# A graph layer on one core: another start for the first tiles, and four adjacency loads asked for one a step

## The chip, the core and the metric

The kernel runs on one core of a Trainium2 chip. The core has a matrix engine (TensorE, PE in the profile), VectorE (DVE), ScalarE (ACT), GpSimd (POOL) and SyncE (SP); each takes its instructions in the order in which the program lists them, and they wait for each other on semaphores. Data moves between the chip's memory and the on-chip buffer by DMA; here SP, ACT and POOL ask for transfers. The metric is the device time of one execution in microseconds.

## The reference

With 8192 nodes, 256 features and a 0/1 adjacency matrix of 8192 x 8192 32-bit integers:

```python
h = relu(layernorm(x))                 # rows of 256
a = adj.astype(float)                  # 8192 x 8192
x1 = a @ h / a.sum(axis=1)             # mean over the neighbours
out = x + concat([x1, h], 1) @ weight + bias
```

## The kernel before

The program multiplies by the weights first, so that each row of `h` gives a row `g = h W1`, which the adjacency matrix is multiplied with later, and a row `z = x + h W2`, which is stored to `out` and fetched again at the end.

**Stage one** (to about 112 us) runs over 32 tiles j of 256 rows (two halves u of 128). For each tile:
- VectorE takes the statistics (`norm_stats`, or `first_half` and `first_join` for tiles 0 to 3) and works out the scales of the norm (`norm_root`, `norm_square`, `norm_half`, `norm_last`; tiles 0 to 3 one by one, later tiles four at a time), with a square root on ScalarE in between (`sqrt_var`).
- ScalarE forms `h` (`relu`, L384), TensorE transposes it (`transpose_h`, L910, four products into `p_t`), ScalarE copies it out in 16 bits (`high_hT`, L391) and VectorE makes the rest that 16 bits lose (`low_hT`, L608).
- TensorE multiplies by the two halves of the weights (`weigh`, L922 and L927; i = 0 for g, i = 1 for z), twelve products each, into `acc_a` (even tiles) or `acc_b` (odd tiles). For tile 0 the products with the high part come first, because the weights must be scaled by a power of two and split (`largest_weight`, a product with `p_max`, `weight_scale`, `high_weight` at L395, `split_weight` at L634).
- ScalarE copies g out (`take_g`, L403), GpSimd forms three sums of blocks of it (`right_sums`, L302 to L305), ScalarE rounds them (`high_forms`, L410), and VectorE and GpSimd make the rests (`low_forms`, L621; `low_rest`, L295). These right-hand forms serve a product of 2x2 blocks with seven multiplications in stage two.
- VectorE makes z in place of x (`make_z`, L615), and SP stores it (`store_z`).

The buffers are few: `g` three deep, `h` three, `p_t` and the accumulators two. TensorE may write the accumulator of z of tile j only after tile j - 2 has been read (`weigh_z` waits for `z_done`).

**Stage two** runs over 32 pairs of row blocks p, four chunks c each: 4 MB of adjacency are loaded by GpSimd's DMA queue (`load`, four parts of 512 KB for each half y), VectorE transposes the blocks (L667, L671) and forms the left sums S1 to S4 (L679, L683, L687), and TensorE multiplies 56 times a chunk (L950). ScalarE copies the accumulators out (L464); GpSimd and VectorE join the parts and add z and the bias (L323).

The order of the work in stage one is written out by hand for the first six steps on each engine, and runs in a loop over steps s from there. On GpSimd the loop starts with s = 3: step s does `low_rest(s - 3)`, `right_sums(s - 1)`, and, in steps 26 to 29, one part of a load. The first load, `load(0, 0, 0)` with its four parts, stands in front of the loop. What it brings is first read in step 26 of VectorE's loop (`blocks(0, 0, 0, 0)`), to fill stage one's last steps.

At the start TensorE runs products that nobody uses (`constant_products`, L1022): 24 while the first rows of x arrive (`WARM`) and 12 while the weights are scaled (`FILL`). They read the identity matrix, so they wait for GpSimd's constants (`consts`).

Of the kernel before, what the change touches and what calls it, by code (L numbers as in the profile page):

```python
# [5 lines left out]
def graph_layer_kernel(nc: bass.Bass, x: bass.AP, adj: bass.AP, weight: bass.AP, bias: bass.AP, out: bass.AP):  # L6
# [31 lines left out]
    WARM, FILL = 24, 12  # L38
# [8 lines left out]
    LOAD_AT = 26  # L47
    FILL_AT = (26, 28)
# [18 lines left out]
    with ctx:  # L67
# [33 lines left out]
        spread = w_ring[:, 4 * F + P:4 * F + 2 * P]  # L101
        h_ring = ring[:, 1].rearrange("p s c -> p (s c)").bitcast(fp32)
# [8 lines left out]

        ident16 = ident.bitcast(fp16)
# [29 lines left out]
        consts = sem("consts")  # L142
        cstep = sem("cstep")
# [17 lines left out]
        z_done = sem("z_done")  # L161
        unscale_ready = sem("unscale_ready")
# [56 lines left out]
        def _(sp):  # L219
# [11 lines left out]
            def store_z(b):  # L231
                sp.wait_ge(z_done, 2 * b + 2)
                for g in (0, 2, 1, 3):
                    sp.dma_start(tiles_of(out, b, g), xb[b % XR][K * g:K * g + K].rearrange("p u e f -> p u (e f)"))\
                      .then_inc(z_sent[b], 16)
# [39 lines left out]
        def _(pool):  # L275
# [6 lines left out]

            step(pool.memset(ident[:, :], 0.0))
# [22 lines left out]

            def load_part(p, y, slot, q):
# [21 lines left out]
            load(0, 0, 0)  # L329
            for s in range(3, NQ + 1):  # L330
                if s + REST < LATE[0]:
                    low_rest(s + REST)
                right_sums(s + EVAC)
                if s == LOAD_AT:
# [32 lines left out]
        def _(act):  # L367
# [25 lines left out]
            def high_weight(i):  # L393
                act.wait_ge(wscale_ready, 1)
                nc.scalar.activation(w_half[:, 0, :, i], wsb[:, :, i], ACT.Copy, scale=wscale[:, 0:1]).then_inc(w_high, 1)  # L395

            def take_g(j):

                act.wait_ge(g_done, j + 1)
                if j >= GB:  # L400
# [4 lines left out]
                                     scale=DOWN / SCALE).then_inc(g_out, 1)  # L405

# [14 lines left out]
            high_weight(0)  # L421
            high_weight(1)
# [4 lines left out]
            relu(2)  # L427
            sqrt_var(3)
            take_g(1)
            high_hT(2)  # L430
            high_forms(0)
            relu(3)
            sqrt_var(4)
            take_g(2)
            high_hT(3)
            relu(4)
            high_forms(1)
            relu(5)
            high_hT(4)
            take_g(3)  # L440
# [54 lines left out]
        def _(dve):  # L495
# [135 lines left out]
            def split_weight(i):  # L631

                dve.wait_ge(w_high, i + 1)
# [100 lines left out]
            first_square(1)  # L734
            first_half(2, 0)
            first_half_root(1)
            back_scales()
            norm_last(1)
            first_half(2, 1)
            split_weight(0)  # L740
            first_join(2)
            split_weight(1)
            first_half(3, 0)
            norm_root(2)
            first_half(3, 1)
            first_square(2)
            low_hT(1)
            first_half_root(2)
            first_join(3)
            norm_last(2)  # L750
            norm_stats(4)
            norm_stats(5)
            norm_root(3)
            norm_stats(6)
            first_square(3)
            first_half_root(3)
            low_hT(2)
            norm_last(3)
# [4 lines left out]
            dve.wait_ge(unscale_ready, 1)  # L763
            dve.wait_ge(vstep, marks["back"])
            make_z(0)
# [4 lines left out]
            low_hT(3)  # L770
# [5 lines left out]
            make_z(2)  # L776
            norm_stats(10)
            low_hT(5)
            low_forms(1)
# [123 lines left out]
        def _(pe):  # L903
# [9 lines left out]
            def weigh(j, i, part):  # L913

                out, cols = p_gz[j % 2][:, i].rearrange("p (u f) -> p u f", u=2), slice(i * FO, i * FO + FO)
                if part == 0:
                    for a in range(2):
                        if a == 1:
                            pe.wait_ge(hT_ready, j + 1)
                        for u in range(2):  # L920
                            for c in range(FC):
# [16 lines left out]
            def weigh_z(j):  # L938

                after(pe, z_done, j - 1)  # L940
# [16 lines left out]
            def chunk(p, c):  # L957
# [23 lines left out]
                if isinstance(p, int) and p == 0 and first:  # L981
                    pe.wait_ge(g_out, NQ)
                    pe.wait_ge(z_done, NQ)
# [36 lines left out]
            def constant_products(n):  # L1020
                for i in range(n):
                    nc.tensor.matmul(acc_b[:, 0, 0:2 * P], ident16[:, 0:P], ident16, start=True, stop=True)  # L1022

            pe.wait_ge(consts, 1)
            constant_products(WARM)
# [4 lines left out]
            pe.wait_ge(w_high, 1)  # L1030
            pe.wait_ge(hT_high, 1)
            weigh(0, 0, 0)
            pe.wait_ge(w_high, 2)
# [16 lines left out]
            pe.wait_ge(z_done, NQ - 1)  # L1050
# [34 lines left out]
```

## Time and profile before

| | us |
|---|---|
| median of 3 runs | 901.4 |
| lowest and highest | 900.96, 903.52 |
| the profiled execution | 901.22 |
| its span, first to last instruction | 899.5 |
| TensorE busy | 891.9 (99%) |
| VectorE busy | 807.8 (90%) |
| GpSimd busy | 477.5 (53%) |
| ScalarE busy | 173.7 (19%) |

The busy share of TensorE is that of records whose ends are modelled; how dense it runs is seen from the number of products in a stretch. The shares are means over both stages: ScalarE and GpSimd are idle for most of stage two, not of stage one. "Idle before" in a timeline is the time that an engine stood still ahead of that instruction, and the name behind the arrow is what ended it.

### The profile page before, as it was taken

To read this page: it belongs to the slowest core of one execution; us is meant where nothing else is said; L and a number is where in the kernel's file an instruction comes from. 1 tells how busy PE (TensorE), PEld (TensorE's weight loads), DVE (VectorE), ACT (ScalarE), POOL (GpSimd) and SP (SyncE) were. 2 spreads that over 40 slices of the span, in tenths; PEclk is the share of its full clock that TensorE was granted. 3 is DMA by queue.
4 is the path that set the end of the run, shared out by engine and by line. 5 is a ranking of instruction groups with operands and counts; after the bars stand their busy time and mean duration, and the time that the engine had idled before them with its cause. 6 is when DMAs were issued, how large, how long until landed. Compare 5 with 4: busy or idle time off the path is not lost.

```text
span 899.5 us, 21060 instructions
## 1 busy us (share of the span) xinstructions
PE 891.9 (99%) x8102; PEld 792.5 (88%) x8102; DVE 807.8 (90%) x1060; ACT 173.7 (19%) x334; POOL 477.5 (53%) x607
## 2 busy tenths in 40 slices
PE   8999999999999999999999999999999999999998
PEld 6899988888888888888888888888888888888887
DVE  7999999888898898898889888889898888889997
ACT  6999810011111111100011111111100011111110
POOL 3799964455545444555454554454454545554431
PEclk9999999999999999999999999999999999999999
DMA  8964789999999999999999999999999999999941
GB/s 231 243 170 127 161 176 213 219 221 213 206 190 196 198 194 195 191 191 182 198 193 202 195 190 192 178 196 198 194 193 189 190 194 197 198 191 193 187 85 36
DMA packets 93848, 168.78 MB, mean 188 GB/s; under 512 B 10496, under 2 KB 12288, under 8 KB 93824
## 3 DMA queue, kind: packets, MB, share of 16 engines
q0 software_dynamic: 69632, 134.23, 82.2%
q1 hardware_dynamic: 23312, 33.58, 13.1%
q10 hardware_dynamic: 880, 0.66, 0.2%
q8 instruction: 14, 0.23, 0.1%
q14 instruction: 10, 0.08, 0.0%
HBM read 285.87 MB, written 16.78 MB: 336 GB/s over the span
## 4 chain that ended last, share of the span: by engine, by line
PE 84%; DVE 12%; DMA 2%; issue 1%; ACT 1%; POOL 0%; SPq 0%; POOLq 0%
PE acc_a L950 47%; PE acc_b L950 24%; PE acc_c L950 12%; DVE forms L621 3%; DVE ring L608 2%; DVE stage L615 2%; DVE acc_c L587 2%; DMA stage<-in_adj_dram 1%; PE acc_b L1022 1%; DVE ring L667 1%; DVE ring L671 1%; PE p_max L950 0%; DVE ring L679 0%; DMA out_dram<-stage 0%; ACT ring L384 0%
## 5 line engine op out<-in xcount | busy, mean ns | idle before, releaser
L950 PE MATMUL acc_a<-forms,ring 128*128 128x256 f16 x4064 | 484.7, 272 | 0.3 <-DVE ring L683 0.3
L950 PEld LDWEIGHTS acc_a<-forms,ring 128*128 128x128 f16 x4064 | 396.3, 98 | 48.6 <-DVE ring L683 0.6
L308 POOL DMA_DIRECT2D stage<-in_adj_dram x256 | 148.9, 584 | 232.9 <-DVE ring L671 210.6
L950 PE MATMUL acc_b<-forms,ring 128*128 128x257 f16 (+1 forms) x2048 | 266.2, 273 | 0.1
L950 PEld LDWEIGHTS acc_b<-forms,ring 128*128 128x128 f16 x2048 | 199.9, 98 | 24.8 <-DVE ring L679 0.6
L671 DVE STREAM_TRANSPOSE ring<-stage 128x1024 uint32<-128x1024 uint32 x128 | 155.9, 1218 | 36.5 <-PE acc_c L950 36.2
L464 ACT ACTIVATE work<-acc_a 128x512 f32<-128x512 f32 x64 | 38.1, 596 | 665.3 <-PE acc_a L950 665.3
L683 DVE TENSOR_TENSOR ring<-ring 128x2048 f16<-128x2048 f16 x128 | 158.8, 1241 | 4.3
L667 DVE STREAM_TRANSPOSE ring<-stage 128x1024 uint32<-128x1024 uint32 x128 | 158.4, 1237 | 1.5 <-DMA stage<-in_adj_dram 1.5
L950 PE MATMUL acc_c<-forms,ring 128*128 128x257 f16 x1024 | 133.7, 273 | 0.0
L323 POOL TENSOR_TENSOR work<-work,biasb 128x512 f32<-128x512 f32 x32 | 42.7, 1333 | 138.3 <-DMA work<-out_dram 138.3
L687 DVE TENSOR_TENSOR ring<-ring 128x1024 f16<-128x1024 f16 x128 | 108.3, 846 | 4.4
L950 PEld LDWEIGHTS acc_c<-forms,ring 128*128 128x128 f16 x1024 | 99.4, 97 | 13.2
L679 DVE TENSOR_TENSOR ring<-ring 128x1024 f16<-128x1024 f16 x128 | 93.4, 730 | 4.3
L207 POOL TENSOR_TENSOR work<-work 128x896 f32<-128x896 f32 x31 | 65.4, 2109 | 5.1 <-ACT work L464 4.8
L212 POOL TENSOR_TENSOR work<-work 128x256 f32<-128x256 f32 x31 | 40.8, 1316 | 2.4
L384 ACT ACTIVATE ring<-stage,work 128x256 f32<-128x256 f32 x64 | 34.8, 592 | 3.8 <-DVE work L564 3.7
L922 PE MATMUL acc_a<-ring 128*128 128x256 f16 x256 | 33.0, 273 | 0.7 <-DVE stage L615 0.5
L922 PE MATMUL acc_b<-ring 128*128 128x256 f16 x256 | 33.4, 273 | 0.1
L302 POOL TENSOR_TENSOR work<-work 128x256 f32<-128x256 f32 x32 | 24.8, 776 | 15.7 <-ACT work L403 15.6
L714 DVE SCALAR_TENSOR_TENSOR work<-work,rdeg 128x256 f32<-128x256 f32 x62 | 27.4, 483 | 4.0
L410 ACT ACTIVATE forms<-work 128x896 f16<-128x896 f32 x32 | 30.3, 947 | 2.8 <-POOL work L305 2.7
(84 smaller groups left out, 543.9 us busy)
## 6 DMA issues: line engine op xcount, KB each, us to landing
stage<-in_adj_dram POOLq DMA_DIRECT2D x256, 512.0 KB, 9.0
out_dram<-stage SPq DMA_DIRECT2D x64, 128.0 KB, 2.3
work<-out_dram SPq DMA_DIRECT2D x128, 64.0 KB, 3.1
out_dram<-work SPq DMA_DIRECT2D x124, 64.0 KB, 1.7
stage<-in_x_dram SPq DMA_DIRECT2D x60, 128.0 KB, 3.2
stage<-in_x_dram ACTq DMA_DIRECT2D x4, 64.0 KB, 3.0
stage<-in_x_dram SPq DMA_DIRECT2D x4, 64.0 KB, 2.9
ring<-in_L_gnn_weight_dram SPq DMA_DIRECT2D x2, 128.0 KB, 3.3
```

The costliest lines, as they stand in the source:

```text
L207: step(1, eng.tensor_tensor(pc[:, :, 0:H], pc[:, :, 0:H], pc[:, :, H:2 * H], ALU.add))
L212: step(5, eng.tensor_tensor(cb[:, 1:4:2], cb[:, 4:6], pc[:, M5:M5 + 1, 0:H].broadcast_to([P, 2, H]), ALU.subtract))
L308: pool.dma_start(stage[K * q:K * q + K, slot], adj_v[p, y, q]).then_inc(staged[slot], 16)
L323: pool.tensor_tensor(zt[:, :, :], zt[:, :, :], biasb[:, :].rearrange("p (a f) -> p a f", a=1).broadcast_to([P, 2, FO]), ALU.add)\
L464: nc.scalar.activation(dst, src, ACT.Copy).then_inc(evac, 1)
L667: nc.vector.transpose(ring_u[:, b, A11:A12 + 1], stage_u[:, slot, 0, :, :, w:w + CW])\
L671: nc.vector.transpose(ring_u[:, b, A21:A22 + 1], stage_u[:, slot, 1, :, :, w:w + CW])\
L679: nc.vector.tensor_tensor(ring[:, b, S1], ring[:, b, A21], ring[:, b, A22], ALU.add)\
L683: nc.vector.tensor_tensor(ring[:, b, S3:S2 + 1:S2 - S3], ring[:, b, A11:S1 + 1:S1 - A11], ring[:, b, A21:A11 + 1:A11 - A21], ALU.subtract) ...
L687: nc.vector.tensor_tensor(ring[:, b, S4], ring[:, b, A12], ring[:, b, S2], ALU.subtract)\
L922: nc.tensor.matmul(out[:, u], hT[:, j % 2, a, u, c, :], wparts[:, 0, c, cols], start=(u == 0 and c == 0 and a == 0), stop=False, skip_grou ...
L950: last = nc.tensor.matmul(acc[to], ring_e[:, b, left, w, :, e], forms[:, 2 * (8 * y + w0 + w) + e, right, 0:width], start=(fresh and c == ...
```

## The change

Two things are done together.

The first tiles: the products of the warm-up read a tile of ones that GpSimd fills first of all (`tile_ready`), so they don't wait for the constants, and there are 29 of them, not 24. The first half of the weights is rounded in two pieces (c = 0 and c = 1), and the first products of tile 0 go by c, each c waiting for its piece. z of tile 0 is no longer made by VectorE: ScalarE copies the scaled product out (`copy_z`) and GpSimd adds it to x (`add_z`); the counts of `z_done` are one lower for it. TensorE runs g of tile 1 ahead of the last products of tile 0 and the transposes of tile 2 ahead of z of tile 1. The orders of ScalarE and VectorE for tiles 0 to 5 are rearranged.

The loads: `load(0, 0, 0)` leaves its place in front of GpSimd's loop. Its four parts are asked for at the end of steps 5, 6, 7 and 8, one in each.

```diff
-    WARM, FILL = 24, 12
+    WARM, FILL = 29, 12
+    FIRST_AT = (5, 6, 7, 8)
...
             def store_z(b):
-                sp.wait_ge(z_done, 2 * b + 2)
+                if b == 0:
+                    sp.wait_ge(z_added, 1)
+                sp.wait_ge(z_done, 2 * b + 1)
...
+            pool.memset(forms[:, 0, 0, 0:2 * P], 1.0).then_inc(tile_ready, 1)
             step(pool.memset(ident[:, :], 0.0))
...
+            def add_z(j):
+
+                pool.wait_ge(z_copied, j + 1)
+                z = xb[j // 2 % XR][:, :, j % 2]
+                pool.tensor_tensor(z, z_copy, z, ALU.add).then_inc(z_added, 1)
...
             for j in range(2):
                 right_sums(j)
-            load(0, 0, 0)
+            add_z(0)
             for s in range(3, NQ + 1):
                 if s + REST < LATE[0]:
                     low_rest(s + REST)
                 right_sums(s + EVAC)
+                if s in FIRST_AT:
+                    load_part(0, 0, 0, FIRST_AT.index(s))
...
+            def copy_z(j):
+
+                act.wait_ge(gz_done, j + 1)
+                act.wait_ge(unscale_ready, 1)
+                nc.scalar.activation(z_copy, p_gz[j % 2][:, 1].rearrange("p (u f) -> p u f", u=2), ACT.Copy,
+                                     scale=unscale[:, 0:1]).then_inc(z_copied, 1)
...
-            high_weight(0)
-            high_weight(1)
+            high_weight(0, slice(0, 1))
+            high_weight(0, slice(1, 2))
+            high_weight(1, slice(0, FC))
             relu(1)
             sqrt_var(2)
             high_hT(1)
             take_g(0)
             relu(2)
+            take_g(1)
             sqrt_var(3)
-            take_g(1)
             high_hT(2)
-            high_forms(0)
+            copy_z(0)
             relu(3)
-            sqrt_var(4)
             take_g(2)
             high_hT(3)
+            sqrt_var(4)
+            high_forms(0)
             relu(4)
-            high_forms(1)
             relu(5)
             high_hT(4)
+            high_forms(1)
             take_g(3)
             high_hT(5)
             high_forms(2)
...
             first_square(1)
+            back_scales()
+            first_half_root(1)
+            norm_last(1)
             first_half(2, 0)
-            first_half_root(1)
-            back_scales()
-            norm_last(1)
             first_half(2, 1)
+            first_join(2)
             split_weight(0)
-            first_join(2)
+            norm_root(2)
             split_weight(1)
-            first_half(3, 0)
-            norm_root(2)
-            first_half(3, 1)
             first_square(2)
             low_hT(1)
             first_half_root(2)
+            first_half(3, 0)
+            norm_last(2)
+            first_half(3, 1)
+            norm_stats(4)
             first_join(3)
-            norm_last(2)
-            norm_stats(4)
             norm_stats(5)
             norm_root(3)
+            first_square(3)
+            low_hT(2)
+            first_half_root(3)
+            norm_last(3)
             norm_stats(6)
-            first_square(3)
-            first_half_root(3)
-            low_hT(2)
-            norm_last(3)
             norm_stats(7)
             sum_parts(4)
             square_parts(4)
             join_parts(4)
-            dve.wait_ge(unscale_ready, 1)
-            dve.wait_ge(vstep, marks["back"])
-            make_z(0)
+            low_hT(3)
             norm_root(4)
             norm_square(4)
             norm_half(4)
             norm_last(4)
-            low_hT(3)
+            dve.wait_ge(unscale_ready, 1)
+            dve.wait_ge(vstep, marks["back"])
             make_z(1)
             norm_stats(8)
             low_forms(0)
             norm_stats(9)
             low_hT(4)
             make_z(2)
+            low_forms(1)
+            low_hT(5)
             norm_stats(10)
-            low_hT(5)
-            low_forms(1)
             make_z(3)
...
             def weigh_z(j):
 
-                after(pe, z_done, j - 1)
+                if j == 2:
+                    pe.wait_ge(z_copied, 1)
+                after(pe, z_done, j - 2)
...
-                        for u in range(2):
-                            for c in range(FC):
+                        for c in range(FC):
+                            if j == 0 and i == 0 and a == 0:
+                                pe.wait_ge(w_high, c + 1)
+                            for u in range(2):
                                 nc.tensor.matmul(out[:, u], hT[:, j % 2, a, u, c, :], wparts[:, 0, c, cols],
...
+            pe.wait_ge(tile_ready, 1)
+            constant_products(WARM)
             pe.wait_ge(consts, 1)
-            constant_products(WARM)
             transpose_h(0)
...
             weigh(0, 0, 1)
+            weigh_g(1)
             pe.wait_ge(w_ready_z, 1)
             weigh(0, 1, 1)
-            for j in range(1, 4):
+            transpose_h(2)
+            weigh_z(1)
+            for j in range(2, 4):
                 weigh_g(j)
                 transpose_h(j + 1)
                 weigh_z(j)
```

## Rows read from the trace of the kernel before

**Rows 1.** Stretches: length, busy us (count) by engine, clock, DMA share, GB/s.

```profile
20.00:25.00 5.00, 4.54 (x42) 4.15 (x43) 4.49 (x15) 4.71 (x10) 4.83 (x7) 1.00 1.07 181
...
50.00:60.00 10.00, 10.00 (x94) 9.07 (x93) 9.86 (x28) 9.62 (x19) 9.45 (x15) 1.00 0.63 173
```

**Rows 2.** Timeline, TensorE: start, us, engine, line, instruction, count, idle before.

```profile
2.51 5.30 PE L1022 MATMUL acc_b<-work 128*128 128x256 f16 x24 [2.51 <-POOL forms L289]
7.61 1.02 PE L910 MATMUL p_t<-work,ring 128*128 128x128 f32 x4
...
10.38 1.92 PE L922 MATMUL acc_a<-ring 128*128 128x256 f16 x16 [0.22 <-ACT ring L395]
...
20.46 1.05 PE L922 MATMUL acc_a<-ring 128*128 128x256 f16 x8 [0.51 <-DVE stage L615]
...
27.94 0.66 PE L910 MATMUL p_t<-work,ring 128*128 128x128 f32 x4
...
34.25 0.66 PE L910 MATMUL p_t<-work,ring 128*128 128x128 f32 x4
...
49.66 0.60 PE L910 MATMUL p_t<-work,ring 128*128 128x128 f32 x4
...
120.45 1.05 PE L950 MATMUL acc_a<-forms,ring 128*128 128x256 f16 x8 [0.29 <-DVE ring L683]
...
137.98 1.91 PE L950 MATMUL acc_a<-forms,ring 128*128 128x256 f16 x16
```

**Rows 3.** Timeline, VectorE.

```profile
8.88 0.29 DVE L641 TENSOR_REDUCE wtop<-p_max 128x1 f32<-128x128 f32 x1 [0.57 <-PE p_max L1028]
...
19.65 0.75 DVE L615 SCALAR_TENSOR_TENSOR stage<-acc_a,unscale,stage 128x512 f32<-128x512 f32 x1
...
23.09 0.55 DVE L621 TENSOR_TENSOR forms<-work,forms 128x384 f16<-128x384 f32 x1
...
27.24 1.31 DVE L621 TENSOR_TENSOR forms<-work,forms 128x384 f16<-128x384 f32 x1
...
133.50 1.25 DVE L667 STREAM_TRANSPOSE ring<-stage 128x1024 uint32<-128x1024 uint32 x1 [1.48 <-DMA stage<-in_adj_dram]
```

**Rows 4.** Timeline, ScalarE.

```profile
6.24 1.09 ACT L384 ACTIVATE ring<-stage,work 128x256 f32<-128x256 f32 x2 [0.95 <-DVE work L564]
...
9.60 1.34 ACT L395 ACTIVATE ring<-ring,wscale 128x512 f16<-128x512 f32 x2
...
18.15 1.09 ACT L384 ACTIVATE ring<-stage,work 128x256 f32<-128x256 f32 x2
...
21.29 1.09 ACT L384 ACTIVATE ring<-stage,work 128x256 f32<-128x256 f32 x2 [0.29 <-DVE work L564]
...
26.81 1.08 ACT L384 ACTIVATE ring<-stage,work 128x256 f32<-128x256 f32 x2
...
43.19 0.96 ACT L410 ACTIVATE forms<-work 128x896 f16<-128x896 f32 x1
...
47.19 1.07 ACT L384 ACTIVATE ring<-stage,work 128x256 f32<-128x256 f32 x2
```

**Rows 5.** Timeline, GpSimd.

```profile
0.87 0.20 POOL L283 MEMSET work<- 128x128 f32 x1 [0.29 <-POOLq L1073]
...
18.40 2.46 POOL L308 DMA_DIRECT2D stage<-in_adj_dram  x4
...
27.01 1.12 POOL L295 TENSOR_TENSOR forms<-work,forms 128x512 f16<-128x512 f32 x1
...
29.30 0.73 POOL L302 TENSOR_TENSOR work<-work 128x256 f32<-128x256 f32 x1 [1.17 <-ACT work L403]
...
42.70 0.46 POOL L305 TENSOR_TENSOR work<-work 128x128 f32<-128x128 f32 x1
...
118.65 4.58 POOL L308 DMA_DIRECT2D stage<-in_adj_dram  x8
...
133.07 1.09 POOL L323 TENSOR_TENSOR work<-work,biasb 128x512 f32<-128x512 f32 x1 [0.91 <-DMA work<-out_dram]
```

More of the change, by code:

```diff
@@ L101, in graph_layer_kernel @@
         spread = w_ring[:, 4 * F + P:4 * F + 2 * P]
+        z_copy = w_ring[:, 6 * F:8 * F].rearrange("p (u f) -> p u f", u=2)
         h_ring = ring[:, 1].rearrange("p s c -> p (s c)").bitcast(fp32)
@@ L110, in graph_layer_kernel @@
         ident = work[:, 8 * GB * H + 8 * NQ:8 * GB * H + 8 * NQ + P]
-        ident16 = ident.bitcast(fp16)
         pc = work[:, 0:7 * 257].rearrange("p (s f) -> p s f", s=7)
@@ L142, in graph_layer_kernel @@
         consts = sem("consts")
+        tile_ready = sem("tile_ready")
         cstep = sem("cstep")
@@ L161, in graph_layer_kernel @@
         z_done = sem("z_done")
+        z_copied = sem("z_copied")
+        z_added = sem("z_added")
         unscale_ready = sem("unscale_ready")
@@ L391, in high_hT, with high_weight @@
                 nc.scalar.activation(hT[:, j % 2, 0], p_t[j % 2][:, :, :, :], ACT.Copy).then_inc(hT_high, 1)
-            def high_weight(i):
+            def high_weight(i, c):
                 act.wait_ge(wscale_ready, 1)
-                nc.scalar.activation(w_half[:, 0, :, i], wsb[:, :, i], ACT.Copy, scale=wscale[:, 0:1]).then_inc(w_high, 1)
+                nc.scalar.activation(w_half[:, 0, c, i], wsb[:, c, i], ACT.Copy, scale=wscale[:, 0:1]).then_inc(w_high, 1)
             def take_g(j):
@@ L631, in split_weight @@
             def split_weight(i):
-                dve.wait_ge(w_high, i + 1)
+                dve.wait_ge(w_high, i + 2)
                 nc.vector.scalar_tensor_tensor(out=w_half[:, 1, :, i], in0=wsb[:, :, i], scalar=wscale[:, 0:1],
@@ L982, in chunk @@
                     pe.wait_ge(g_out, NQ)
-                    pe.wait_ge(z_done, NQ)
+                    pe.wait_ge(z_done, NQ - 1)
                 pe.wait_ge(s1_ready, n + 1)
@@ L1021, in constant_products @@
                 for i in range(n):
-                    nc.tensor.matmul(acc_b[:, 0, 0:2 * P], ident16[:, 0:P], ident16, start=True, stop=True)
+                    nc.tensor.matmul(acc_b[:, 0, 0:2 * P], forms[:, 0, 0, 0:P], forms[:, 0, 0, 0:2 * P],
+                                     start=True, stop=True)
+            pe.wait_ge(tile_ready, 1)
+            constant_products(WARM)
             pe.wait_ge(consts, 1)
-            constant_products(WARM)
             transpose_h(0)
@@ L1029, in _ @@
             constant_products(FILL)
-            pe.wait_ge(w_high, 1)
             pe.wait_ge(hT_high, 1)
             weigh(0, 0, 0)
-            pe.wait_ge(w_high, 2)
+            pe.wait_ge(w_high, 3)
             weigh(0, 1, 0)
@@ L1049, in _ @@
             pe.wait_ge(g_out, NQ - 1)
-            pe.wait_ge(z_done, NQ - 1)
+            pe.wait_ge(z_done, NQ - 2)
             for c in range(CHUNKS):
```

## The prediction

> **What bounds the kernel now.** I read the page, then the table of stretches, then the timelines engine by engine from the start to 140 us. From about 34 us TensorE issues without a hole: 94 matmuls fall into 10 us [rows 1], and the one printed wait of stage two's start is 0.29 us at 120.45 [rows 2]. The work of TensorE is fixed, so the whole time is: when its dense run begins, plus what is lost later. Before that run there are the warm-up products, 24 in 5.30 us, 0.22 us each, where a product of this size in the dense run takes 0.11 (10 us by 94): the lower of the two clock levels, 1.2 GHz. After it come small holes until the transposes of tile 8 at 34.25. Call those transposes T8, those of tile 6 T6 (27.94) [rows 2]. They are the anchors: T6 starts 0.05 us behind the end of relu(6), T8 waits for relu(8) (34.25 - 27.94 is 0.2 us more than two tiles of 3.06), and everything after T8 is dense. A gain at tile 0 is worth only what of it is still there at T6 and T8.
>
> The other engines are hardly freer: in 50 to 60 us VectorE is busy 9.86 of 10 us, ScalarE 9.62, GpSimd 9.45 [rows 1]. At the end of stage one VectorE decides: the product at 120.45 waits for its sum S2/S3 [rows 2]. And the load that follows, asked for by GpSimd at 118.65, is waited for by VectorE for 1.48 us until 133.50; behind two transposes and two sums of VectorE, some 4.4 us by the like ones (estimate), TensorE takes the product of S2 and S3 at 137.98, with almost nothing to spare [rows 2, 3, 5].
>
> **The change, part by part.**
>
> *Warm-up on a tile of its own.* One more memset of 128x256 f16 comes first on GpSimd; the memset of the same bytes takes 0.20 us from 0.87 [rows 5], so TensorE starts near 1.15 instead of 2.51. 29 products at 0.22 us end near 7.5 (earlier if the clock rises under way), where 24 end at 7.81 today; relu(0) ends at 7.33 [rows 4], so tile 0's transposes start about 0.2 us earlier, and at the higher level they take 0.66 (as T6) in place of 1.02 us [rows 2]. The wait of VectorE for the maximum's product, 0.57 us at 8.88 [rows 3], goes. Gain here: 0.5 to 0.6 us on VectorE, the same on the weights.
>
> *The first weight half in two pieces.* The two copies take 1.34 us from 9.60, and the first product waits for the first whole one until 10.38 [rows 2, 4]. With halves and the 0.55 us from above it can start near 9.6. Price: one more ScalarE instruction, about 0.2 us, before relu(1).
>
> *z of tile 0 off VectorE.* VectorE loses one instruction of 0.75 us (0.67 to the next start), and the 0.51 us that TensorE waits for it at 20.46 goes [rows 2, 3]. ScalarE gets a copy of 0.6 us, GpSimd an add of 1.09 us (same shape as the bias add at 133.07), before its low_rest(0) [rows 5]; GpSimd then waits for high_forms(0), so it hides there. For tiles 2 and 3 the relaxed waits cost nothing: z_copied comes some 2 us before it is asked for.
>
> *The new orders.* I walked the queues with the durations of the trace and 0.05 us from one engine to the next (estimates). relu(1), relu(2) and relu(3) come 0.75, 0.6 and 0.45 us earlier; relu(3) starts at 17.7 in place of 18.15 [rows 4]. The gain shrinks because dependent small VectorE operations now stand closer together, with nothing between them, and low_hT(1) and low_hT(2) are waited for (some 0.15 and 0.3 us). Then comes the step on which I put most: low_hT(3) now stands ahead of norm_root(4). It needs relu(3), T3 and the ScalarE copy, about 20.1, so VectorE idles 0.3 us, and the norms of tiles 4 to 7 end later: relu(4) starts near 21.7, not 21.29 [rows 4]. From relu(4) to relu(6) ScalarE has the same seven instructions in another order, 5.5 us (21.29 to 26.81) with 0.3 us idle today. So relu(6) starts at 26.8 to 26.9 again, and T6 is at 27.95 again. Nearly all that was won has gone into holes of TensorE before T6. What remains: VectorE, less one z, comes to the norms of tiles 8 to 11 about 0.5 us earlier, so T8 follows its predecessor without the 0.2 us hole. TensorE is then **0.2 us earlier** from T8 on. Bounds of this part: the wait at 8.88, the z and VectorE's idle time in 20 to 25 us would be 0.57 + 0.67 + 0.51 [rows 1, 3], **1.75 us** won; on the other side stand relu(4)'s 0.4 us.
>
> *The four loads one a step.* Together they take 2.46 us of GpSimd at 18.40 [rows 5], time that today is hidden by the wait for take_g(2). In steps 5 to 8 each costs about 0.6 us behind that step's right_sums. The first falls into idle time (1.17 us before the sums at 29.30 today [rows 5]); the other three, 1.8 us, stand in a queue with hardly a hole (9.45 of 10 us [rows 1]), less the 0.5 us by which ScalarE hands over earlier. So GpSimd is some 1.2 us late from step 9. Behind it: t_ready, and for that ScalarE, which today starts high_forms 0.03 us after GpSimd's last sum (42.70 + 0.46 to 43.19) [rows 4, 5], and behind that relu. relu(13) ends at 48.26, TensorE wants it at 49.66 [rows 2, 4]: 1.4 us of cover. 1.2 us late just fits. Without that cover it would cost TensorE its 1.2 us. GpSimd can pay it back only in the few holes it has. What the loads bring is needed first in step 26, so their landing later costs nothing; and for the relief of the DMA engines until then I give nothing, since VectorE, which reads x, is hardly ever idle [rows 1].
>
> A rule bears on both additions to GpSimd. The row: VectorE's low_forms of tile 0 takes 0.55 us, that of tile 1, started 0.2 us behind a GpSimd low_rest of 1.12 us, takes 1.31 [rows 3, 5]. The Trainium skill, SBUF — State Buffer, section "Who interferes with whom", says that a VectorE instruction with two SBUF inputs and a GpSimd instruction that reads SBUF shut each other out, whoever came first. By that rule, which the row agrees with, the new add would cost VectorE up to 0.76 us if it met such an operation; in my walk it meets statistics, with one input, so I take zero.
>
> *End of stage one.* TensorE's 0.2 us is worth having only if VectorE and the load at 118.65 move too. VectorE has 0.5 us in hand near 33 us and gives some back to GpSimd's lateness. I take 0.2.
>
> **The sum.** The profiled execution took 901.22 us (span 899.5), 0.18 below the median of 901.4. 901.22 - 0.2 = **901.0 us**, no change that can be measured: a measurement of this kernel tells about 0.3%, 2.7 us, from nothing.
>
> **The rivals.**
>
> (a) *The early gain survives.* If low_hT(3) isn't late, relu(4) starts before 21.29, T6 moves forward by up to 0.8 us, and VectorE carries 0.9 to 1.75 us to the end. For it: VectorE does lose 0.67 us of work and 0.57 of waiting [rows 3]. Against it: ScalarE, with one more copy, and the chain norm, relu, transposes, copy. 899.5 to 900.3 us. Chance 0.24.
>
> (b) *Slower by GpSimd's queue.* If the lateness from the three loads passes the 1.4 us of cover at tile 13, TensorE stalls for the rest, and if GpSimd has not caught up by 118.65, the load there is late by all of it, one to one, with no slack at 137.98 [rows 2]. At the most 1.8 us and VectorE's 0.4 from relu(4): 901.6 to 903.2 us. For it: GpSimd's 9.45 of 10 us [rows 1]. Against: the 1.4 us, and that VectorE's own lateness leaves the ports to GpSimd. Chance 0.20.
>
> (c) *The clock.* TensorE's early holes grow (0.9 us before tile 4's transposes, by the walk) and it falls back to 1.2 GHz: 28 products a tile at 0.22 in place of 0.11 us cost 3 us a tile. In the trace holes of 0.46 us in all in 20 to 25 us did not do it [rows 1]. 904 us or more. Chance 0.03.
>
> (d) *It doesn't do what it says:* the spread changes nothing because the DMA engines weren't in anyone's way. That is in the forecast.
>
> **How the numbers follow.** Forecast (900.4 to 901.6) 0.53, (a) 0.24, (b) 0.20, (c) 0.03. Faster by over 0.3% needs less than 898.7, below the end of (a), so several of my bounds wrong: 0.03. Slower by over 0.3%, above 904.1: (c) and a little of (b), 0.04. The rest, 0.93, is within 0.3%. The range holds the forecast and most of both rivals: 899.4 to 902.8 us.
>
> **What would show it.** Right: relu(3) near 17.7 and relu(4) near 21.7; T6 near 27.9; T8 near 34.05; GpSimd 0.6 us late at the sum that starts at 42.70 today, and 1.2 a step later; the hole at 120.45 still there. Wrong: T6 before 27.3 (then (a)), a hole of TensorE between 45 and 60 us or VectorE's wait at 133.5 longer than 1.5 us with products delayed behind it (then (b)), products of 0.22 us after 10 us (then (c)).

## The result, and the profile after

The changed kernel takes **902.8 us** (median; 901.66 to 906.65), the kernel before in the same sitting 900.88: a ratio of 1.0024 [1.0016, 1.0032], 1.9 us more. The profiled execution took 902.81 us (span 901.1) against 901.22 (899.5), so the trace holds 1.6 us of it.

The first place to look is VectorE, from 37 us to the end of stage one. The timeline after (`low_hT` is L631 here, `make_z` L638, `low_forms` L644):

```profile
37.03 0.69 DVE L631 TENSOR_TENSOR ring<-p_t,ring 128x512 f16<-128x512 f32 x1 [0.26 <-ACT ring L405]
...
38.30 1.46 DVE L644 TENSOR_TENSOR forms<-work,forms 128x384 f16<-128x384 f32 x1
39.69 0.74 DVE L638 SCALAR_TENSOR_TENSOR stage<-acc_b,unscale,stage 128x512 f32<-128x512 f32 x1
...
42.40 1.00 DVE L644 TENSOR_TENSOR forms<-work,forms 128x384 f16<-128x384 f32 x1
...
45.79 1.16 DVE L644 TENSOR_TENSOR forms<-work,forms 128x512 f16<-128x512 f32 x1
46.87 0.74 DVE L638 SCALAR_TENSOR_TENSOR stage<-acc_b,unscale,stage 128x512 f32<-128x512 f32 x1
...
95.63 0.69 DVE L631 TENSOR_TENSOR ring<-p_t,ring 128x512 f16<-128x512 f32 x1 [0.38 <-ACT ring L405]
...
135.10 1.25 DVE L690 STREAM_TRANSPOSE ring<-stage 128x1024 uint32<-128x1024 uint32 x1 [1.61 <-DMA stage<-in_adj_dram]
```

The same rows of the kernel before (L608, L615, L621), which the prediction doesn't use:

```profile
37.01 0.69 DVE L608 TENSOR_TENSOR ring<-p_t,ring 128x512 f16<-128x512 f32 x1 [0.26 <-ACT ring L391]
...
38.28 0.85 DVE L621 TENSOR_TENSOR forms<-work,forms 128x384 f16<-128x384 f32 x1
39.05 0.74 DVE L615 SCALAR_TENSOR_TENSOR stage<-acc_b,unscale,stage 128x512 f32<-128x512 f32 x1
...
41.76 0.55 DVE L621 TENSOR_TENSOR forms<-work,forms 128x384 f16<-128x384 f32 x1
...
44.78 0.68 DVE L621 TENSOR_TENSOR forms<-work,forms 128x512 f16<-128x512 f32 x1
45.37 0.74 DVE L615 SCALAR_TENSOR_TENSOR stage<-acc_b,unscale,stage 128x512 f32<-128x512 f32 x1
...
94.18 0.69 DVE L608 TENSOR_TENSOR ring<-p_t,ring 128x512 f16<-128x512 f32 x1 [0.38 <-ACT ring L391]
```

At 37 us the two kernels are level (0.02 apart): whatever the new first tiles do is over by then. At the `make_z` behind the three `low_forms` of tiles 4 to 6 VectorE is 1.50 us late (46.87 - 45.37), and it stays so to 95.63 (+1.45). Those three make it, without any wait of VectorE: 1.46 + 1.00 + 1.16 = 3.62 us where they took 0.85 + 0.55 + 0.68 = 2.08. Their growth, 1.54 us, covers VectorE's whole loss.

GpSimd's timeline after, where the loads are L320, `low_rest` L301, and the sums L308 to L311:

```profile
32.01 0.74 POOL L320 DMA_DIRECT2D stage<-in_adj_dram  x1
...
34.78 0.73 POOL L308 TENSOR_TENSOR work<-work 128x256 f32<-128x256 f32 x1 [0.88 <-ACT work L417]
...
36.91 0.60 POOL L320 DMA_DIRECT2D stage<-in_adj_dram  x1
37.52 1.15 POOL L301 TENSOR_TENSOR forms<-work,forms 128x512 f16<-128x512 f32 x1
38.61 0.73 POOL L308 TENSOR_TENSOR work<-work 128x256 f32<-128x256 f32 x1
...
43.79 0.46 POOL L311 TENSOR_TENSOR work<-work 128x128 f32<-128x128 f32 x1
...
96.16 0.74 POOL L308 TENSOR_TENSOR work<-work 128x256 f32<-128x256 f32 x1 [0.73 <-ACT work L417]
```

Between 34.78 and 96.16 GpSimd waits for nobody. Before, its queue was as full, from 34.75 to 94.71:

```profile
34.75 0.73 POOL L302 TENSOR_TENSOR work<-work 128x256 f32<-128x256 f32 x1 [1.11 <-ACT work L403]
...
94.71 0.73 POOL L302 TENSOR_TENSOR work<-work 128x256 f32<-128x256 f32 x1 [0.72 <-ACT work L403]
```

The first load, at 32.01, takes 0.23 of the 1.11 us that GpSimd idled; the other three have nowhere to hide. The sum that ended at 43.16 before ([rows 5], 42.70) now ends at 44.25, and ScalarE, which needs it, waits (`relu` is L398, `high_forms` L431):

```profile
18.25 1.09 ACT L398 ACTIVATE ring<-stage,work 128x256 f32<-128x256 f32 x2 [0.50 <-DVE work L587]
...
22.30 2.08 ACT L398 ACTIVATE ring<-stage,work 128x256 f32<-128x256 f32 x4 [0.59 <-DVE work L587]
...
40.65 0.95 ACT L431 ACTIVATE forms<-work 128x896 f16<-128x896 f32 x1 [0.20 <-POOL work L311]
...
44.28 0.95 ACT L431 ACTIVATE forms<-work 128x896 f16<-128x896 f32 x1 [0.20 <-POOL work L311]
...
47.83 0.95 ACT L431 ACTIVATE forms<-work 128x896 f16<-128x896 f32 x1 [0.20 <-POOL work L311]
```

TensorE, to be laid beside [rows 2] (L932 are the transposes, L946 the products with the weights, L976 those of stage two, L1048 the warm-up):

```profile
1.24 5.27 PE L1048 MATMUL acc_b<-forms 128*128 128x256 f16 x29 [1.24 <-POOL forms L288]
7.97 0.63 PE L932 MATMUL p_t<-work,ring 128*128 128x128 f32 x4 [1.46 <-ACT ring L398]
...
28.54 0.65 PE L932 MATMUL p_t<-work,ring 128*128 128x128 f32 x4
...
34.71 0.60 PE L932 MATMUL p_t<-work,ring 128*128 128x128 f32 x4
...
50.46 0.60 PE L932 MATMUL p_t<-work,ring 128*128 128x128 f32 x4
...
55.02 0.61 PE L946 MATMUL acc_b<-ring 128*128 128x256 f16 x4 [0.47 <-DVE ring L631]
...
121.91 1.05 PE L976 MATMUL acc_a<-forms,ring 128*128 128x256 f16 x8 [0.31 <-DVE ring L706]
...
139.44 1.91 PE L976 MATMUL acc_a<-forms,ring 128*128 128x256 f16 x16
```

T6, T8 and T13 (the transposes of tiles 6, 8 and 13) are 0.60, 0.46 and 0.80 us late. Then comes a hole of 0.47 us at 55.02 that was not there, in which TensorE waits for VectorE's `low_hT`, and from there on it is 1.46 us: 121.91 for 120.45, 139.44 for 137.98.

### The profile page after: what moved, and what is told of

Its sections match the earlier page's. It is cut to its first block, busy times and chain, and to the rows that moved or that the text cites. A ratio compares the mean times of both kernels' runs of the same rounds, so it can differ in the third digit from the quotient of the medians.

```text
span 901.1 us, 21076 instructions
## 1 busy us (share of the span) xinstructions
PE 892.3 (99%) x8107; PEld 791.9 (88%) x8107; DVE 809.3 (90%) x1059; ACT 174.5 (19%) x336; POOL 478.0 (53%) x609
## 4 chain that ended last, share of the span: by engine, by line
PE 84%; DVE 10%; POOL 3%; DMA 2%; issue 1%; ACT 1%; ACTq 0%; POOLq 0%; DVEq 0%
PE acc_a L976 47%; PE acc_b L976 24%; PE acc_c L976 12%; DVE forms L644 2%; DVE ring L631 2%; DVE acc_c L610 2%; DVE stage L638 2%; DMA stage<-in_adj_dram 1%; POOL work L308 1%; POOL work L310 1%; ACT ring L398 1%; POOL stage L320 0%; DVE ring L690 0%; POOL work L311 0%; PE p_max L976 0%
## 5 line engine op out<-in xcount | busy, mean ns | idle before, releaser
L976 PE MATMUL acc_a<-forms,ring 128*128 128x256 f16 x4064 | 484.7, 272 | 0.3 <-DVE ring L706 0.3
L976 PEld LDWEIGHTS acc_a<-forms,ring 128*128 128x128 f16 x4064 | 396.3, 98 | 48.6 <-DVE ring L706 0.6
L320 POOL DMA_DIRECT2D stage<-in_adj_dram x256 | 148.6, 582 | 234.4 <-DVE ring L694 212.2
L976 PE MATMUL acc_b<-forms,ring 128*128 128x257 f16 (+1 forms) x2048 | 266.2, 273 | 0.2 <-DVE ring L702 0.2
L976 PEld LDWEIGHTS acc_b<-forms,ring 128*128 128x128 f16 x2048 | 199.9, 98 | 24.9 <-DVE ring L702 0.7
L976 PE MATMUL acc_c<-forms,ring 128*128 128x257 f16 x1024 | 133.7, 273 | 0.0
L976 PEld LDWEIGHTS acc_c<-forms,ring 128*128 128x128 f16 x1024 | 99.4, 97 | 13.2
L398 ACT ACTIVATE ring<-stage,work 128x256 f32<-128x256 f32 x64 | 34.7, 592 | 4.3 <-DVE work L587 4.3
L946 PE MATMUL acc_b<-ring 128*128 128x256 f16 x256 | 33.8, 273 | 1.0 <-DVE ring L631 0.5
L946 PE MATMUL acc_a<-ring 128*128 128x256 f16 x256 | 33.1, 273 | 0.1
L308 POOL TENSOR_TENSOR work<-work 128x256 f32<-128x256 f32 x32 | 25.1, 786 | 13.6 <-ACT work L417 13.5
L644 DVE TENSOR_TENSOR forms<-work,forms 128x512 f16<-128x512 f32 (+2 forms) x32 | 31.0, 969 | 0.0
L431 ACT ACTIVATE forms<-work 128x896 f16<-128x896 f32 x32 | 30.3, 947 | 3.4 <-POOL work L311 3.3
```

Of the source, the lines that this page charges most:

```text
L320: pool.dma_start(stage[K * q:K * q + K, slot], adj_v[p, y, q]).then_inc(staged[slot], 16)
L398: last = nc.scalar.activation(hf[:, j % HB, u], xb[b % XR][:, u, e], ACT.Relu, bias=nb[:, j, u:u + 1], scale=rs[:, j, u:u + 1])
L644: nc.vector.tensor_tensor(forms[:, j, 0:d, H:2 * H], gt[:, j % GB, 1:d + 1], forms[:, j, 0:d, 0:H], ALU.subtract).then_inc(form_ready, 1)
L946: nc.tensor.matmul(out[:, u], hT[:, j % 2, a, u, c, :], wparts[:, 0, c, cols], start=(u == 0 and c == 0 and a == 0), stop=False, skip_grou ...
L976: last = nc.tensor.matmul(acc[to], ring_e[:, b, left, w, :, e], forms[:, 2 * (8 * y + w0 + w) + e, right, 0:width], start=(fresh and c == ...
```

## The experiments

Each ran against the kernel before in the same sitting. For the whole set one table tells where time went. "T0" is the end of tile 0's transposes; "to 37" is from there to VectorE's `low_hT` that waits 0.26 us for ScalarE (37.03 above); "to 95" from there to the one that waits 0.38 us (95.63). The last column is the sum of all 32 `low_forms`, grouped by line.

| kernel | median us | ratio to before | T0 | to 37 | to 95 | low_forms |
|---|---|---|---|---|---|---|
| before | 900.4 to 900.9 | | 8.63 | 28.38 | 57.17 | 29.7 |
| after | 902.80 | 1.0024 [1.0016, 1.0032] | 8.60 | 28.43 | 58.60 | 31.0 |
| e1 tiles only | 900.73 | 1.0001 [0.9992, 1.0010] | 8.48 | 28.46 | 57.17 | 29.5 |
| e2 loads only | 902.11 | 1.0015 [1.0006, 1.0024] | 7.99 | 28.37 | 58.60 | 31.1 |
| e3 memsets, no spread | 902.33 | 1.0019 [1.0010, 1.0028] | 8.55 | 28.39 | 59.02 | 30.7 |
| e4 tiles, norms first | 900.25 | 0.9998 [0.9989, 1.0007] | 8.28 | 28.16 | 57.15 | 29.4 |
| e5 = e2, forms later | 902.29 | 1.0019 [1.0010, 1.0028] | 7.78 | 28.39 | 58.85 | 29.6 |
| e6 forms later alone | 901.37 | 1.0010 [1.0001, 1.0019] | 8.00 | 28.38 | 57.95 | 29.3 |
| e7 warm-up as before | 900.35 | 0.9999 [0.9990, 1.0008] | 8.96 | 28.14 | 57.14 | 29.3 |
| e8 loads in idle steps | 900.56 | 1.0001 [0.9992, 1.0010] | 8.05 | 28.49 | 57.18 | 29.5 |
| e9 = e2, forms 4, 6 later | 902.27 | 1.0022 [1.0013, 1.0031] | 7.95 | 28.41 | 58.93 | 30.8 |
| e10 forms 4, 6 later alone | 900.53 | 0.9998 [0.9989, 1.0007] | 8.70 | 28.38 | 57.04 | 28.9 |
| e11 one load in step 15 | 900.98 | 1.0009 [1.0000, 1.0018] | 7.87 | 28.71 | 57.60 | 30.0 |
| e12 = e4, loads in idle steps | 901.99 | 1.0015 [1.0006, 1.0024] | 8.53 | 29.47 | 57.16 | 30.7 |
| e13 = e12, a memset for a load | 901.17 | 1.0004 [0.9995, 1.0013] | 8.98 | 28.51 | 57.17 | 29.7 |
| e14 loads ahead of the sums | 902.23 | 1.0018 [1.0009, 1.0027] | 8.02 | 28.64 | 58.14 | 30.7 |

**Which half of the change, and the queue or the transfers?** One half at a time, then the loads' queue time without moving a load:

e1, against the change:

```diff
 add_z(0)
+load(0, 0, 0)
...
-if s in FIRST_AT:
-    load_part(0, 0, 0, FIRST_AT.index(s))
```

e2, against the kernel before:

```diff
-load(0, 0, 0)
...
+if s in (5, 6, 7, 8):
+    load_part(0, 0, 0, s - 5)
```

e3, against the kernel before, at the same place:

```diff
+if s in (5, 6, 7, 8):
+    pool.memset(w_ring[:, 8 * F:8 * F + 640], 0.0)
```

> The changed kernel with its four loads asked for together again, behind add_z(0) and ahead of GpSimd's loop, where the trace after shows 2.4 us of idle time. Theory Q (the three loads that fall into a full GpSimd queue cost the time): 0 to +0.4 us against before; T8 may be 0.4 us late as in the changed kernel, but VectorE is where it is before at 37 us. Theory T (the new start of the tiles costs the time, since T6 is 0.6 us late): +1.4 to +1.9 us, as the whole change. Theory D (the transfers, in 32 to 48 us beside the x loads and z stores, cost the time): 0 us.

> The kernel before with nothing changed but the four loads, one at the end of each of steps 5 to 8. Theory Q: +1.2 to +1.9 us; GpSimd's sums of step 8 start 1 us or more later than before, and VectorE is 1 to 1.5 us late by 50 us. Theory T: 0 us, within 0.3. Theory D: +1.2 to +1.9 us as well, so this run does not part Q from D.

> The kernel before with its four loads together as they were, and in each of steps 5 to 8, where the change has a load, a memset on GpSimd of 128x640 f32 in free space that nobody reads: about 0.6 us of GpSimd's time and no transfer. It computes the same. Theory Q: +1.0 to +1.9 us, VectorE late by 1 us or more at 50 us. Theory D: 0 us, within 0.3, since no transfer moves. Theory T: 0 us.

The tiles alone are no change; the loads alone give 1.3 us of the 1.9 by medians, with intervals that overlap, and "to 95" the same 58.60 as the change. Four memsets of 0.63 us, with the loads together as before, lose as much (902.33, 59.02): it is GpSimd's instruction time in full steps, not when the data travel.

VectorE doesn't pay in the same rows in both. In e2 the `low_forms` of tile 4 is kept out as in the change:

```profile
37.63 1.47 DVE L622 TENSOR_TENSOR forms<-work,forms 128x384 f16<-128x384 f32 x1
```

In e3, with a memset ahead of `low_rest` in place of the load, it starts as far behind `low_rest` (0.81 us, 0.78 in e2) and gets in; the sum of GpSimd is held up instead, and the lateness comes back to VectorE through ScalarE, as a wait that neither e2 nor the kernel before has:

```profile
37.40 1.12 POOL L295 TENSOR_TENSOR forms<-work,forms 128x512 f16<-128x512 f32 x1
38.48 1.05 POOL L302 TENSOR_TENSOR work<-work 128x256 f32<-128x256 f32 x1
```

```profile
38.21 0.73 DVE L623 TENSOR_TENSOR forms<-work,forms 128x384 f16<-128x384 f32 x1
...
50.45 0.69 DVE L610 TENSOR_TENSOR ring<-p_t,ring 128x512 f16<-128x512 f32 x1 [0.43 <-ACT ring L393]
```

The three rows of tiles 4 to 6 sum to 2.87 us there, 0.79 above before, and the loss to 95 us is 1.85. So where GpSimd's queue is full, being let in doesn't save VectorE the time.

**The late relu(4).** The prediction put most on `low_hT(3)` ahead of `norm_root(4)`. Here, against e1, the norms come first again, on VectorE and with their square root on ScalarE:

```diff
+sqrt_var(4)
 high_hT(3)
-sqrt_var(4)
...
+norm_root(4) ... norm_last(4)
 low_hT(3)
-norm_root(4) ... norm_last(4)
```

> As e1_tiles_only, and VectorE works out the norms of tiles 4 to 7 ahead of low_hT(3), as the kernel before does, ScalarE's square root for them standing ahead of high_hT(3). If the step on which the prediction put most is right, relu(4) starts 0.4 to 0.5 us earlier than in e1_tiles_only and T6 by 0.3 to 0.6 us. The time: theory Q -0.5 to +0.2 us against before, since the end of stage one hangs on VectorE and not on T6; theory T -0.5 to -1.0 us against e1_tiles_only.

relu(4) starts at 21.71 (22.20 in e1; 0.20 of the difference is T0), and "to 37" falls by 0.30. The median is half a microsecond below e1's, which the intervals don't separate: a real step in the trace, worth nothing that can be measured.

**The warm-up.** e7 is e4 with 24 warm-up products that wait for the constants again:

```diff
-WARM, FILL = 29, 12
+WARM, FILL = 24, 12
...
 pe.wait_ge(tile_ready, 1)
-constant_products(WARM)
 pe.wait_ge(consts, 1)
+constant_products(WARM)
```

> As e4_tiles_norms_first, with 24 warm-up products that wait for the constants, as the kernel before has it. In the three traces with the early warm-up VectorE gets its first x at 4.1 to 4.4 us, in the three without at 3.9. If the early products do that: 3.9 us here and T0 0.2 to 0.4 us earlier than in e4_tiles_norms_first, the time 0.2 to 0.4 us less. If the landing is chance: anything from 3.8 to 4.4 us. If the early warm-up is worth what the prediction gave it (0.5 us at the weights): the first products of the weights start 0.3 to 0.5 us later than in e4_tiles_norms_first, at 10.2 to 10.5, and the time is 0.3 us more.

No difference by medians (900.35). Its transposes of tile 0 take 1.04 us, as before ([rows 2], 1.02), where those behind the early warm-up take 0.63 in all eight traces that have it. But the late warm-up doesn't always give the lower level: with the start of the kernel before, e3 shows 0.94, and e2, e5, e6, e9 and e10 show 0.64 to 0.66. e2:

```profile
7.33 0.66 PE L911 MATMUL p_t<-work,ring 128*128 128x128 f32 x4 [0.15 <-ACT ring L385]
```

And in the change these transposes began no earlier (7.97, before 7.61), since x had not landed.

**Is spreading itself bad?** The change with one load ahead of the loop and one each at the end of steps 3, 4 and 5, where GpSimd waits for ScalarE (e8); then the last of these in step 15 (e11, `FIRST_AT = (3, 4, 15)`):

```diff
-FIRST_AT = (5, 6, 7, 8)
+FIRST_AT = (3, 4, 5)
...
+load_part(0, 0, 0, 0)
...
-    load_part(0, 0, 0, FIRST_AT.index(s))
+    load_part(0, 0, 0, 1 + FIRST_AT.index(s))
```

> The changed kernel with the four loads still one a step, but earlier: one ahead of GpSimd's loop and one at the end of each of steps 3, 4 and 5, in or just ahead of the idle times of GpSimd that the trace after shows (2.4, 0.9 and 0.9 us). Theory Q (what counts is that the loads stand where GpSimd has no time to spare): 0 to +0.4 us against before, VectorE at its sums of 41 us no later than in e1_tiles_only by over 0.3 us. Theory S (asking for the loads one by one is itself what costs, wherever): +1.2 us or more.

> The first tiles of the change, three loads where GpSimd idles (one ahead of the loop, one each at the end of steps 3 and 4), and the fourth at the end of step 15, far behind the steps of the change, where all engines are full. Theory Q (any 0.6 us of GpSimd's queue in a full step moves every engine by as much and is not paid back): 0.5 to 0.6 us above the run with all four in idle steps (900.56), VectorE's sums at the end of stage one later by that. Rival (it is the neighbourhood of steps 5 to 8, still close to the ramp, that is special; later there is slack): no difference, 900.5 +- 0.2.

In idle steps the spread costs nothing. One load in step 15 costs 0.42 us in "to 95" (0.22 more in "to 37" lies ahead of that load and is not its doing): a little less than expected, and again in VectorE's row. The medians differ by 0.42 as well, which the intervals don't separate. e11, tile 15:

```profile
71.28 1.09 DVE L645 TENSOR_TENSOR forms<-work,forms 128x512 f16<-128x512 f32 x1
```

In e8 it is

```profile
71.22 0.67 DVE L645 TENSOR_TENSOR forms<-work,forms 128x512 f16<-128x512 f32 x1
```

So steps 5 to 8 are not special; a full step far behind them behaves alike, and at 94 us the 0.42 is still there.

**Being shut out, or being late?** GpSimd's lateness could reach VectorE in two ways: by the rows that grow, or through ScalarE, which waits for the sums. `low_forms` was moved behind the next `make_z`, with the loads (e5, e9) and without (e6, e10):

```diff
 make_z(s + EVAC)
+if s in (8, 9, 10):
+    low_forms(s - 4)
...
-low_forms(s + REST)
+if s not in (7, 8, 9):
+    low_forms(s + REST)
```

That is e5 and e6; in e9 and e10 it is steps 8 and 10 and not 7 and 9, so that tile 5's stays in place.

> As e2_loads_only, and VectorE's low_forms of tiles 4, 5 and 6, three rows that are 0.45 to 0.6 us longer there than before, stand one instruction later, behind the next step's make_z. GpSimd's queue is as late as in e2_loads_only. Theory P (VectorE loses the time because the late GpSimd instructions now run when low_forms wants its two inputs): most of it comes back, since by the trace of e2_loads_only the GpSimd sums in the way end 0.3, 0.1 and 0 us after the new starts: 0 to +0.6 us against before, and the three rows together 0.9 us shorter. Theory W (VectorE and TensorE lose it because ScalarE waits for GpSimd's sums): +1.2 to +1.6 us against before, as e2_loads_only.

> The control for e5_loads_forms_later: the kernel before with only that move of low_forms, its loads together as they were. Both theories: within 0.4 us of before. Theory P, more closely: the row of tile 4 may lose its 0.3 us of blocking, 0 to -0.3 us; it may be as much worse if another tile's row meets a sum.

> The kernel before with the four loads one a step in steps 5 to 8, and low_forms of tiles 4 and 6 put behind the next step's make_z on VectorE; that of tile 5, which fills VectorE's wait for the square root, stays. Theory P (the loads cost because they push GpSimd's sums under low_forms, which then runs 1.0 to 1.5 us instead of 0.55 to 0.85): with two of the three rows taken out of the way only tile 5's 0.45 us is left, so at most 0.6 us above its control without the loads. Theory W (GpSimd's lateness itself passes on, through ScalarE, which waits for the sums, to relu and from there to all): 1.2 to 1.5 us above its control, though low_forms of tiles 4 and 6 are short again.

> The control: the kernel before with its loads together, and low_forms of tiles 4 and 6 behind the next step's make_z. Both theories: within 0.3 us of the kernel before; if the move costs more by itself, only the difference of the two runs counts.

In e5 the rows are short again (0.81, 0.55, 0.70; 0.72, 0.96 and 0.78 in e6), and the loads still cost 0.92 us over the control e6. VectorE stands still instead, for a square root that ScalarE comes to late (0.66 us in e6):

```profile
41.94 0.21 DVE L539 RECIPROCAL acc_c<-work 128x8 f32<-128x8 f32 x1 [0.98 <-ACT work L376]
```

The control lost 0.9 us by itself, because `low_forms(5)` no longer filled that wait, so e9 and e10 left it there. The control is clean now (900.53), and the loads cost 1.74 us: more than either theory had. `low_forms(5)` grew to 1.67 us (0.55 in e10), and three later ones by 0.2 to 0.3 each. Moving a row out of the way lets another one meet GpSimd or brings the lateness through ScalarE; neither move got the loads' time back in full.

**Idle time is not free either.** e12 puts the two best pieces together, e4 and the loads of e8 (both diffs stand above):

> The first tiles of the change with the norms of group 4 ahead of low_hT(3) (as in the run at 900.25) and the loads one each ahead of the loop and at the end of steps 3, 4 and 5. If spreading the loads over idle steps is worth anything by itself beside four together in idle time: 899.7 to 900.1 us. If only queue time in full steps counts (Q): the same as 900.25 within 0.3 us, and no kernel of this family is faster than before by what can be measured.

It is 901.99, though each piece alone was level. "To 95" is 57.16, untouched; what the trace shows of the loss up to there lies before 37 us. VectorE, tile 1:

```profile
26.20 1.81 DVE L645 TENSOR_TENSOR forms<-work,forms 128x384 f16<-128x384 f32 x1
```

The same row in e4:

```profile
25.96 0.76 DVE L643 TENSOR_TENSOR forms<-work,forms 128x384 f16<-128x384 f32 x1
```

GpSimd around it, in e12:

```profile
25.16 0.60 POOL L320 DMA_DIRECT2D stage<-in_adj_dram  x1
25.77 1.14 POOL L301 TENSOR_TENSOR forms<-work,forms 128x512 f16<-128x512 f32 x1
26.86 0.74 POOL L308 TENSOR_TENSOR work<-work 128x256 f32<-128x256 f32 x1
```

and ScalarE, which waits for what VectorE does next:

```profile
32.02 0.30 ACT L390 ACTIVATE work<-spread_v,eps 128x8 f32<-128x8 f32 x1 [1.56 <-DVE spread_v L556]
```

GpSimd has 1.37 us of idle time ahead of the sums of tile 5 (35.74), so its lateness is paid back at once. Yet VectorE loses 1.05 us in this one row and 0.27 in that of tile 2 (0.82 for 0.55), together 1.32; "to 37" is 1.31 longer than e4's. `low_forms` ends 0.41 us behind the second GpSimd operation (28.01 and 27.60): it was kept out for two in a row. In the change it was the same at 38.30 (39.76, and the sum at 38.61 ends at 39.34). So it was in e2 (37.63) and in e9 (41.06). In every other row of these traces in which `low_forms` starts during a `low_rest`, it gets in ahead of GpSimd's next operation. The difference in the rows: where it is kept out twice, `low_rest` stands directly behind the asking for a load. Two kernels were made for that. In e13 the load of step 3 is asked for ahead of the loop, and a memset of the same length holds its place in time; e14 is the change with each load ahead of its step's `right_sums`:

e13, against e12:

```diff
 load_part(0, 0, 0, 0)
+load_part(0, 0, 0, 1)
...
+if s == 3:
+    pool.memset(w_ring[:, 8 * F:8 * F + 640], 0.0)
-if s in FIRST_AT:
+if s in FIRST_AT[1:]:
     load_part(0, 0, 0, 1 + FIRST_AT.index(s))
```

e14, against the change:

```diff
+if s in FIRST_AT:
+    load_part(0, 0, 0, FIRST_AT.index(s))
 right_sums(s + EVAC)
-if s in FIRST_AT:
-    load_part(0, 0, 0, FIRST_AT.index(s))
```

> The kernel of the run at 901.99 (norms first, loads ahead of the loop and in steps 3, 4 and 5) with the load of step 3 asked for ahead of the loop, where GpSimd idles, and a memset of 128x640 f32 (0.63 us, as long as a load's 0.60) in its place, so that all GpSimd work behind it keeps its place in time. Theory H (the instruction ahead matters: where low_rest stands directly behind the asking for a load, VectorE's low_forms is kept out of the buffer for low_rest and the sum behind it, 1.81 us; behind another instruction it gets in between them): low_forms of tile 1 runs 1.1 to 1.3 us, VectorE is 0.5 to 0.7 us earlier than there, 901.3 us or less. Rival (the place in time alone decides): 1.8 us again and 902.0.

> The change with each of its four loads between low_rest and right_sums of its step and not behind right_sums. GpSimd's work is the same, and it is as late as in the change; but VectorE finds GpSimd asking for a load, not reading the buffer, right behind low_rest. If the cost is GpSimd's lateness alone, passed on through ScalarE: 902.6 to 903.0 as in the change, with waits of VectorE for ScalarE in place of the long low_forms. If it is mostly VectorE being shut out: low_forms of tiles 4 to 6 sum to 2.1 to 2.6 us (3.62 in the change, 2.08 before) and the time is 901.0 to 901.8.

e13, VectorE, tile 1:

```profile
26.67 1.09 DVE L648 TENSOR_TENSOR forms<-work,forms 128x384 f16<-128x384 f32 x1
```

and GpSimd:

```profile
25.62 0.63 POOL L349 MEMSET ring<- 128x640 f32 x1
26.21 1.13 POOL L301 TENSOR_TENSOR forms<-work,forms 128x512 f16<-128x512 f32 x1
27.29 1.05 POOL L308 TENSOR_TENSOR work<-work 128x256 f32<-128x256 f32 x1
```

VectorE now gets in behind `low_rest` (27.76, 0.42 after its end), and it is the sum of GpSimd that is held up (1.05). 1.09 us for 1.81, and 901.17 for 901.99 (the intervals overlap): with e3 that makes four rows with a memset ahead of `low_rest`, all let in, and four with a load there, all kept out twice. It is the load just ahead that matters for the row, and in e12, where GpSimd has idle time behind it, the row is most of the loss. e14 came out between its two theories (902.23). One row, tile 4, VectorE:

```profile
37.92 1.48 DVE L644 TENSOR_TENSOR forms<-work,forms 128x384 f16<-128x384 f32 x1
```

beside GpSimd's

```profile
37.62 0.60 POOL L320 DMA_DIRECT2D stage<-in_adj_dram  x1
38.23 0.74 POOL L308 TENSOR_TENSOR work<-work 128x256 f32<-128x256 f32 x1
```

`low_forms` starts while GpSimd does nothing but ask for a load, and still ends 0.43 us behind the sum after it. The three rows sum to 3.16 us, 1.08 above before; VectorE's loss from its wait at 36.66 to the `make_z` behind `low_forms(6)` at 46.02 is 1.00 (9.36 us, before 8.36). With the same work for GpSimd as in the change, less shutting out goes with less loss: 0.97 in place of 1.43 in "to 95", though 0.21 more in "to 37"; the medians (902.23, 902.80) are not separated by their intervals.

## Why the prediction was wrong

**The step that failed** is the one on the four loads: GpSimd "some 1.2 us late from step 9", hidden by "1.4 us of cover" at tile 13. The sum puts nothing for them; alone they cost 1.3 us (e2). The direction was rival (b)'s, and 902.8, also the upper end of the stated range, lies in its 901.6 to 903.2. In part that is luck: (b) has TensorE run out of cover at tile 13, where no hole came; the lateness went through VectorE's rows, and TensorE's hole, at 55.02, is a wait for VectorE.
- The lateness was about right: +0.63, +1.09 and +1.50 us at the ends of the sums of tiles 6 to 8, a tile earlier and 0.3 us more than forecast.
- The cover was read at the wrong engine. 1.4 us was what TensorE had at T13. ScalarE had 0.03 us at the row the prediction itself quotes [rows 4, 5], and VectorE none. A lateness is hidden only if every engine on its way has room.
- The "few holes" for paying back were none. 9.45 of 10 us [rows 1] looked like 5% in hand; it is the gap between instructions. GpSimd's timeline has no wait between 34.75 and 94.71.
- The biggest carrier was named and applied to the wrong operation. In these rows VectorE's two-input operation and GpSimd's reads keep each other out; this was weighed for the new add, not for the `low_rest` and sums that the loads push along. Every later row of GpSimd moves under another one of VectorE's. In the change this is VectorE's loss row by row. The Trainium skill, SBUF — State Buffer, section "Who interferes with whom", has that rule, and these rows agree with it in the change (0.85 to 1.46 us). That `low_forms`, started at 38.30, was passed over for a sum that started at 38.61 goes beyond it.
- Shutting out is not needed for the loss: e3 lost as much with shorter rows and a wait for ScalarE, and e5 lost 0.92 us over its control with none of the three rows long. How much lateness alone would cost if there were no shutting out at all stays open, since e3, e5 and e9 removed some meetings and met others.

**The first tiles.** In sum right (e1: no change), and the walk was right where it bore on the orders: relu(3) and relu(4), forecast at 17.7 and 21.7, came at 18.25 and 22.30, both 0.5 to 0.6 late because x landed at 4.42, not 3.92: with the same orders and x at 3.87 and 3.84, e8 has them at 17.72 and 21.77, e14 at 17.69 and 21.74. e4 shows the price of the order (0.30). The expected 0.2 us at T8 and the "0.5 us in hand near 33 us" were not there: VectorE starts the same statistics at 33.00 in the change and 32.98 before. Wrong was what the anchors meant: T8 was 0.46 late without harm at 37 us. The table has the simpler reading. From T0's end to VectorE at 37 us it is 28.37 to 28.41 us in all seven kernels with the old first tiles, however early T0 was: the ramp is rigid, and only a shorter chain in it (e4 28.16, e7 28.14) is a gain. That z left VectorE took nothing from that chain.

**The start.** The earlier warm-up ended at 6.51 (forecast near 7.5, or earlier with the clock), but TensorE then idled 1.46 us for x. The first rows of x landed between 3.62 and 4.80 us in these sixteen profiles, with either warm-up, so the 0.5 us of this pair of traces says nothing on the edit. Nor is the 1.02 us of [rows 2], from which a part of the gain was reckoned, always there without it: five of seven traces with the old start show 0.64 to 0.66. The first product with weights began at 10.23, forecast near 9.6 (9.68 and 9.65 in e8 and e14, where x landed earlier).

**The end of stage one** went as rival (b) had it: the load at 118.65 moved to 120.11, the product of S2 and S3 to 139.44, one to one, and VectorE's wait there grew from 1.48 to 1.61.

## What to carry to other kernels

Before an instruction is moved into a queue, look in that queue's timeline for a wait to put it in, not at its busy share; a queue without a printed wait has nothing to hide it in (0.42 us lost for one load of 0.60 in e11). Then follow the lateness to every engine that takes something from this one and read the room there, row by row. And where VectorE has operations with two inputs in the on-chip buffer, see which GpSimd operation each would meet after the move: here 0.6 us on GpSimd cost up to 1.05 us on VectorE, even where GpSimd itself had idle time.

## What was not expected of the hardware

- Asking for a 512 KB load from GpSimd's queue takes 0.60 us of it (0.74 for the kernel's first, where it is asked for alone).
- `low_forms` of 128x384, kept out by GpSimd, ends 0.40 to 0.43 us behind the operation that kept it out. With a load directly ahead of `low_rest` it was kept out for two operations in a row (1.46, 1.47, 1.67 and 1.81 us in the change, e2, e9 and e12), with a memset there for one (0.73 and 1.10 in e3, 1.09 in e13; 1.04 for 128x512). In e14 it started while a load was being asked for and was kept out until the sum behind it had ended (1.48). Why a load makes that difference isn't shown.
- TensorE idled 1.46 us behind the warm-up and the next products were still at the higher level (0.63 us for four transposes).
